# First-batch loads, first context products, a constant and a copy in a cross-attention and FFN kernel: order of start changed

### What does this kernel compute?

```python
def xattn(x, cross_input):          # x is layernormed first
    q = _heads(x @ Wq + bq); k = _heads(x @ Wk + bk); v = _heads(x @ Wv + bv)
    att = jnp.einsum('bhqd,bhkd->bhqk', q, k) * scale
    att = jnp.where(causal[None, None], att, -jnp.inf)
    y = jnp.einsum('bhqk,bhkd->bhqd', jax.nn.softmax(att, axis=-1), v)
    qc = _heads(x @ Wcq + bcq)
    kc = _heads(cross_input @ Wck + bck); vc = _heads(cross_input @ Wcv + bcv)
    attc = jnp.einsum('bhqd,bhkd->bhqk', qc, kc) * scale
    y = y + jnp.einsum('bhqk,bhkd->bhqd', jax.nn.softmax(attc, axis=-1), vc)
    return y.transpose(0, 2, 1, 3).reshape(x.shape[0], T, C) @ Wp + bp
def ffn(x):                          # x is layernormed first
    def step(c, xt):
        ft = jax.nn.sigmoid(xt @ wf.T + c @ uf.T + bf)
        it = jax.nn.sigmoid(xt @ wi.T + c @ ui.T + bi)
        gt = jnp.tanh(xt @ wc.T + c @ uc.T + bc)
        return ft * c + it * gt, None
    c_final, _ = lax.scan(step, c0, x)
    return jnp.tanh(jnp.einsum('tbi,oi->tbo', x, wo) + c_final @ uo.T + bo)
x = x + xattn(layernorm(x), ctx)
x = x + ffn(layernorm(x))
```

### What was edited?

The first context load of batch 1 and x of batch 1 wait until the context of batch 0 has landed; wproj, rows and wp are sent only when x of batch 0 has landed, each with its own semaphore. PE runs the first two places of batch 0 (context units and value units) ahead of the transposes of x; for that the first two batches are taken out of PE's loop. The ones in the key tiles of slot 0 are set by POOL, after the layernorm factors of batch 0, not by DVE at its start. ACT copies the first self maxima before it waits for the stores of stage A, not after.

```diff
@@ SyncE
             load_x(0, 0)
             load_ctx(0, 0)
+            sp.wait_ge(ctx_loaded[0], 16)
             load_x(1, 1)
             load_ctx(1, 1)
@@ GpSimd
             factors(0)
+            pool.wait_ge(norm_ready, 1)
+            for n, k in enumerate((kc_sb[0], k_sb[0])):
+                nc.gpsimd.memset(k[ROWS:ROWS_M, :, :], 1.0).then_inc(ones_set[0], 1)
+                pool.wait_ge(ones_set[0], n + 1)
             with pool.Fori(0, B // 2 - 1) as i:
...
             def add_bias(t):
+                pool.wait_ge(rows_loaded, 16)
                 pool.wait_ge(xc_loaded, t * 16 + 16)
@@ ScalarE
             act.dma_start(cols[:, :], b_cols).then_inc(wctx_loaded, 16)
-            act.dma_start(rows[:, :, :], b_rows.partition_broadcast(P)).then_inc(wctx_loaded, 16)
+            act.wait_ge(x_loaded[0], 16)
             act.dma_start(wproj[:, :, :, :], w_proj).then_inc(w_loaded, 16)
-            act.dma_start(wp[:, :, :], w_p).then_inc(w_loaded, 16)
+            act.dma_start(rows[:, :, :], b_rows.partition_broadcast(P)).then_inc(rows_loaded, 16)
+            act.dma_start(wp[:, :, :], w_p).then_inc(wp_loaded, 16)
...
-            wait_phase_a(act)
             COPY_AFTER = G - 1
...
             copy_maxima(0, 0, unit_of(-1, 0, SMAX_T))
+            wait_phase_a(act)
             batch_b(0, True, False)
@@ TensorE
-            def batch_a(i, half, last):
+            def batch_a(i, half, last, first=False):
...
                     if place == FIRST_SELF:
-                        pe.wait_ge(w_loaded, 16 * W_DMAS)
+                        if first:
+                            pe.wait_ge(consts_made, 6)
+                            x_transposed(0, 0)
+                        pe.wait_ge(w_loaded, 16)
                         pe.wait_ge(xt_ready, b * NC + NC)
...
-            pe.wait_ge(consts_made, 6)
-            x_transposed(0, 0)
             pe.wait_ge(wctx_loaded, 16 * WCTX_DMAS)
-            with pe.Fori(0, B // 2 - 1) as i:
+            batch_a(0, 0, False, first=True)
+            batch_a(0, 1, False)
+            with pe.Fori(1, B // 2 - 1) as i:
...
+            pe.wait_ge(wp_loaded, 16)
             tokens_by(y_all[:, 0, :, :], wp, 0)
@@ VectorE
-            for k in (kc_sb[0], k_sb[0]):
-                nc.vector.memset(k[ROWS:ROWS_M, :, :], 1.0).then_inc(ones_set[0], 1)
...
             dve.wait_ge(wctx_loaded, 16 * WCTX_DMAS)
+            dve.wait_ge(rows_loaded, 16)
```

More of the change, by code:

```diff
@@ L162, in block_kernel @@
         w_loaded = sem("w_loaded")
+        rows_loaded = sem("rows_loaded")
+        wp_loaded = sem("wp_loaded")
         wffn_loaded = sem("wffn_loaded")
@@ L246, in block_kernel @@
         STATS_AT, JOIN_AT, FACTORS_AT, XHAT_AT, TRANSPOSE_AT = 3, 4, 5, 8, 11
-        WCTX_DMAS, W_DMAS = 3, 2
+        WCTX_DMAS = 2
         GATES = 3 * NC
```

### What does the profiler show before the change?

The page is one execution under the profiler, slowest core; times in us unless marked ns, Lnnn a source line. Parts: engine busy times, 40 slices in busy tenths (PEclk is TensorE's granted clock), DMA queues, the critical chain, the costliest instruction groups (busy, mean ns, idle before and its releaser), DMA issues.

```text
span 2056.3 us, 38846 instructions
## 1 busy us (share of the span) xinstructions
PE 1946.7 (95%) x10784; PEld 730.5 (36%) x10784; DVE 1641.2 (80%) x3636; ACT 1252.6 (61%) x2544; POOL 347.0 (17%) x449
## 2 busy tenths in 40 slices
PE   6999899999999999999999999999999999699993
PEld 4666323333332333233233323332333332255552
DVE  6888889999898999799889879997999996153445
ACT  3444157777776777677677767776777777321122
POOL 4666520011000000001001000000000111111112
PEclk9999789999999999999999999999999999899997
DMA  4999842222222222222222222322222220000002
GB/s 166 333 333 348 290 112 63 62 64 78 77 77 68 74 63 63 64 63 63 64 63 77 77 64 73 84 63 63 63 63 63 63 78 6 24 21 10 20 0 82
DMA packets 115879, 184.05 MB, mean 90 GB/s; under 512 B 17248, under 2 KB 85344, under 8 KB 115424
## 3 DMA queue, kind: packets, MB, share of 16 engines
q1 hardware_dynamic: 114960, 179.55, 28.0%
q10 hardware_dynamic: 720, 2.11, 0.3%
HBM read 115.18 MB, written 61.68 MB: 86 GB/s over the span
## 4 chain that ended last, share of the span: by engine, by line
PE 88%; DVE 4%; issue 3%; ACT 2%; DMA 1%; POOL 0%; DVEq 0%; SPq 0%; ACTq 0%; POOLq 0%
PE ps L926 24%; PE ps L905 20%; PE ps L948 17%; PE ps L943 4%; PE ps L1045 4%; PE ps L1054 4%; PE ps L840 4%; PE ps L1024 3%; DVE mx_c L1242 2%; PE ps L852 2%; PE ps L835 2%; PE ps L855 1%; ACT probs L744 1%; PE ps L960 1%; DMA v_d<-v_st 1%
## 5 line engine op out<-in xcount | busy, mean ns | idle before, releaser
L744 ACT ACTIVATE probs<-ps 128x512 f32<-128x512 f32 (+4 forms) x2176 | 1040.5, 572 | 396.1 <-PE ps L905 395.6
L1242 DVE TENSOR_REDUCE mx_c<-ps 128x1 f32<-128x512 f32 x1536 | 957.1, 680 | 104.3 <-PE ps L948 100.5
L948 PE MATMUL ps<-kc_sb,cq_sb 96*128 96x512 bf16 x1536 | 543.2, 391 | 3.2 <-ACT neg L755 2.6
L905 PE MATMUL ps<-cq_sb,kc_sb 98*128 98x512 bf16 (+1 forms) x1664 | 541.1, 379 | 1.7 <-issue 1.3
L926 PE MATMUL ps<-probs,v_sb 128*17 128x512 f32 (+4 forms) x4352 | 539.7, 568 | 1.3 <-issue 0.2
L948 PEld LDWEIGHTS ps<-kc_sb,cq_sb 96*128 96x128 bf16 x1536 | 123.7, 97 | 465.2 <-issue 217.8
L1231 DVE CUSTOM_DVE_ANT_0 ps<-ps,mask_qk 128x128 f32<-128x128 f32 (+3 forms) x512 | 236.0, 519 | 60.7 <-PE ps L943 56.6
L905 PEld LDWEIGHTS ps<-cq_sb,kc_sb 98*128 98x128 bf16 (+1 forms) x1664 | 161.8, 99 | 185.9 <-ACT probs L744 50.4
L607 POOL TENSOR_SCALAR_AFFINE_SELECT probs<-probs 128x512 f32<-128x512 f32 x128 | 81.2, 634 | 860.2 <-ACT probs L744 860.1
L943 PE MATMUL ps<-k_sb,q_sb 96*128 96x128 bf16 (+3 forms) x512 | 136.3, 323 | 13.9 <-DVE mx_s L1231 12.2
L905 PE MATMUL ps<-q_sb,k_sb 98*128 98x256 bf16 (+3 forms) x512 | 126.4, 316 | 13.5 <-issue 13.5
(11 more groups left out here) (96 smaller groups left out, 1457.8 us busy)
## 6 DMA issues: line engine op xcount, KB each, us to landing
kc_sb<-kc_d SPq DMA_DIRECT2D x192, 200.1 KB, 3.1
kc_d<-kc_st SPq DMA_DIRECT2D x16, 1200.8 KB, 6.4
v_d<-v_st SPq DMA_DIRECT2D x8, 2312.0 KB, 11.0
v_sb<-v_d SPq DMA_DIRECT2D x32, 578.0 KB, 4.3
k_sb<-k_d SPq DMA_DIRECT2D x192, 64.0 KB, 2.7
q_sb<-q_d SPq DMA_DIRECT2D x192, 64.0 KB, 2.5
cq_sb<-cq_d SPq DMA_DIRECT2D x192, 64.0 KB, 2.3
ctx_in<-in_ctx_t SPq DMA_DIRECT2D x8, 800.5 KB, 13.0
```

The source lines that it names most:

```text
L744: nc.scalar.activation(buf[0:keys, h, lo:T], ps[0:keys, h, lo:T], ACT.Exp, scale=float(1.0 / np.sqrt(D))).then_inc(probs_ready, 1)
L905: nc.tensor.matmul(ps[0:keys, h, lo:T], lhs[g][0:ROWS_M, h, j * P:j * P + keys], rhs[g][0:ROWS_M, h, lo:T], start=True, stop=True).then_in ...
L948: mm = nc.tensor.matmul(bank[:, :], cq_sb[ng][0:ROWS, h, qt * P:(qt + 1) * P], kc_sb[ng][0:ROWS, h, c * BANK:(c + 1) * BANK], start=True, ...
L1242: nc.vector.tensor_reduce(out=mx_c[:, c, qt * G + h:qt * G + h + 1], in_=bank[:, :], op=ALU.max, axis=AX.X).then_inc(used, 1)
```

### How long did it take before?

| what | value |
|---|---|
| profiled execution, its own time | 2058.06 us |
| its span | 2056.3 us |
| PE busy | 1946.7 us (95%) |
| DVE busy | 1641.2 us (80%) |
| PE busy from 60 to 180 us (stage A) | 120.0 of 120 us, granted clock 1.00 |
| granted clock from 240 to 262 us | 0.50 |
| DMA share from 60 to 180 us | 0.94 and 0.90, 333 and 326 GB/s |
| first batch of stage A after the first, PE | 46.23 to 71.84 us |
| DVE's two constant fills of ones | 5.39 and 1.76 us, from 2.39 to 9.92 us |
| sizes: x 512 KB, context 800.5, wctx 256, rows 512, wproj 1024, wp 256 | |

### Did it help?

New time over old: 0.9959, so close to no change.

The kernel after took 2049.93 us (median of 5 runs, 2048.54 to 2051.14), the kernel before 2060.01 us in the 5 runs that now stand beside it. The ratio is 0.9959, 95% interval 0.9946 to 0.9973: by the ratio 8.4 us less, by the interval 5.6 to 11.1 us; the two medians lie 10.1 us apart. The profiled execution has a span of 2048.8 us, before 2056.3.

What follows compares the result with a forecast made beforehand. Start and passage to stage B were taken as bound by something other than the engines' work, stage A by PE. 8 us at the start plus 0.5 at the passage made 8.5 us: 2050 us, range 2046 to 2056.

Steps and rivals of the forecast that it cites:

- the sum: Whole kernel: 8 us from the earlier first self projection plus 0.5 us at the passage to stage B, 8.5 us, giving 2050 us.
- the size of the early start: Start of batch 0: the first self projection moves from 24.35 us to about 16, 8 us gained.
- the first batch's gain: Stage A: what is gained before the first self projection, 8 us, should stay gained to the end, as PE is busy throughout.
- which load binds: Start: x landing about 6.8 us, context 8, weights 15.5; x transposed and copied by 15.5, first self projection about 16.
- Two terms: Start: x lands at about 6.8 us and is ready at about 12.8; wproj takes about 8 us, landing at 15.5.
- the likeliest case: Whole kernel: likeliest 2050 us, with the first self projection at about 16 us; faster by over 0.3%: 0.68.
- the copy of the first maxima: Passage to stage B: ACT's earlier copy gains 0.5 of DVE's 2.54 us idle, as cross scores follow SP's sending.
- the fills of ones: Start: POOL's fills, some 7 us, end near 18 us, when its first cut is due, and cost nothing.
- The rival: Start: PE, starting earlier with gaps, held at half clock for a batch of 25.6 us; about 2075 us; slower: 0.05.

### Why the prediction came out as it did

**The main cause.** The time fell because the first batch's x and context land with little else in flight. With all loads sent at once again, and every other part of the change kept, the kernel took 2055.1 us, 0.9984 of the kernel before in the runs beside it (0.9975 to 0.9994), where the whole change took 2049.93 us, a ratio of 0.9959 (0.9946 to 0.9973). The context landed at 13.5 us and not at 7.8, and the lead (how much earlier than in the profile of before the same instruction starts) at the end of stage A was 2.78 us and not 8.64. PE is the bound engine of stage A, and nothing in that stage took the early start back: the first self projection led by 8.87 us, the first product of stage B's maxima, 200 us later, by 8.64. The loads don't stand alone: without the new order of PE's products the lead there is 3.0 us shorter, without the fills on POOL 3.9. With the loads' 5.9 that is more than 8.64, so each price holds only with the other parts kept.

**Held: the sum and the size of the early start.** The forecast was 2050 us, with the first self projection moved from 24.35 to about 16; measured 2049.93 and 15.48. That the first batch's gain would stay to the end of stage A was right, and so was letting PE take the context units while x is normalised: with the transposes of x ahead of them again the lead at the end of stage A was 5.62 us (2052.52 us, a ratio of 0.9959, by time not parted from the change). That the sum of 8.5 us meets the measured 8.4 is in part luck: the lead grew to 10.54 us by the first cross scores, and later stages, which the forecast had at nothing, took 3.0 us back.

**Missed: which load binds.** The forecast had x land at 6.8 us and be normalised at 12.8, and the projection weights land only at 15.5, as late as x was transposed. In the trace x lands at 5.7 and is normalised at 11.52, and the weights are there at 11.0 us. Neither sets the first projection. The context's landing at 7.8 us does, and behind it four context and value steps that take 5.8 us, most of it at half pace; PE reaches the transposes at 13.66, when x has waited 2.1 us. Two terms were too long and one, PE's half pace on its first products, was left out of the likeliest case; that they cancel to half a microsecond is luck. The context's landing does not count in full either: with the copy of the maxima put back it landed 0.7 us later (PE began at 8.58 us), PE left the half pace sooner after its start, and the first self projection came only 0.2 us later.

**Missed by size: the copy of the first maxima.** Of DVE's 2.54 us gap 0.5 was counted, because before the change SP's queue let the cross scores go at 278.44 us and would do so whatever DVE did. SP does bind there: in five of the six profiles, before and after the change among them, the cross scores start 2.53 or 2.54 us behind its sending of the maxima. With the copy put back behind the stores they started 4.22 us behind it, as PE came to them 1.7 us after SP would have released them. So the term measures 1.7 us, in one execution. The 1.9 us by which the lead grew over that passage (8.64 to 10.54) do not measure it, as SP binds on both sides: from the issue of its last store to its next issue SP took 0.65 us less after the change, and one issue in the profile of before took 1.82 us instead of 0.59. The lines of before:

```profile
230.27 0.96 SPq L406 DMA_DIRECT2D v_d<-v_st  x1
242.20 0.59 SPq L431 DMA_DIRECT2D kc_sb<-kc_d  x1
...
270.52 1.82 SPq L431 DMA_DIRECT2D q_sb<-q_d  x1
```

How late PE is varied too. Its clock came back about 4 us after the last of the first maxima's products began in the profile of before and in the one with the transposes first, and 9 to 10 us after it in the other four. Where it came back early, PE waited 0.98 and 1.86 us for SP; in the other four it came within 0.2 us of SP's release or after it. One execution made the other chain look free.

**Incomplete: the fills of ones.** That they cost nothing on POOL was right (they end at 16.76 us, the first cut starts at 18.10). But they are also what lets the early x be used: set by DVE again they end at 9.9 us, x's statistics start at 9.96 instead of 5.71, and the lead at the end of stage A is 4.75 instead of 8.64 us. By time (2052.91 us, a ratio of 0.9978, 0.9961 to 0.9995) that run is not parted from the change; its rows part it.

**The rival.** PE held at half clock for a whole batch did not come: from 17.4 us to the end of stage A the granted clock was 1.00, and PE was without a break until that stage's last waits. The first products, from 7.86 to about 13.7 us, did run at half pace, as PE's first products also did before the change. With the fills on DVE half clock came once more, for one projection at a granted 0.54, and cost 1.6 us.

**What was gained and lost later.** The profile after shows 10.54 us of lead at the first cross scores and 7.5 at the end. About 1.0 us goes between the seventh and the eighth step of stage B, where a loop begins anew (lead 10.56, then 9.51), and 1.69 us in the last 16 products, 5.42 us at a granted 0.68 against 3.73 at 1.00; these products took 3.73 us in all four runs with one part put back, so that loss belongs to this execution. The smaller loss, 1.0 to 1.9 us, stands in all five profiles against the one of before. At the loop's four later turns all six profiles take 52.6 to 53.2 us for the step, and it is before's first turn, 51.4 us, that stands out; whether that is the change or that one execution is open.

### What carries over to other kernels?

At a start, count the bytes in flight with the first needed loads; holding back what is needed later gave 5.9 us here and did not delay PE, the bound engine, at the users of the held loads. When a load comes earlier, look at what its reader does until then: the fills, hidden before, would have taken back 3.9 us. And where two chains end within a microsecond of each other, don't credit a change with nothing on the strength of one profile.

### What did the runs show of the hardware?

- The first products of each of the six kernels run at half pace, the pace of the lower clock level (1.2 GHz), although the granted clock of the rows reads 1.00 there. Busy time by stretch of the kernel after:

```profile
7.80:13.70 5.90, 5.84 (x13) 3.87 (x14) 0.00 (x0) 3.14 (x5) 5.68 (x5) 1.00 0.96 325
```

In this stretch two products of 401 columns took 1.68 us against 0.83 later. At the start of a program the lengths of the products tell more than the clock column.

- A 2.3 MB store's landing set when SP and POOL went on, and ACT where its copy waits for it. From SP's issue of that store to SP's next issue it was 11.93 us before, 12.08 with the copy put back, and 11.28 to 11.48 in the four profiles with the early copy. Whether the copy causes the difference is open.
- Where the loop of stage B begins anew for the first time, a step takes from 51.4 us (before) to 53.3 us (transposes first again) instead of 46.06; the granted clock there, 0.70 from 640 to 650 us in the profile before, was 0.55 from 630 to 640 us after. No run ties the step's length to the clock.
